# First sequence's queries and keys made between the read-out chunks of a two-layer kernel

**Profiler page.** How to read it: one execution, slowest core, us unless ns; L and a number is a source line. 1 busy time by engine, 2 the same in 40 slices (tenths; PEclk the granted TensorE clock), 3 DMA queues, 4 the chain that set the end, 5 groups by cost and what they waited for, 6 DMA issues and landing times.

```text
span 1033.0 us, 21444 instructions
## 1 busy us (share of the span) xinstructions
PE 955.5 (92%) x5656; PEld 746.2 (72%) x5656; DVE 812.1 (79%) x1838; ACT 558.7 (54%) x963; POOL 616.1 (60%) x726
## 2 busy tenths in 40 slices
PE   3786599999999999769999999999999999999998
PEld 2564467777777777558777778778778777777786
DVE  5886588888888888757968878788779689689664
ACT  0443266656565666446556546556555565565554
POOL 7220667676666666366555656665656565566665
PEclk9999699999999999879999999999999999999999
DMA  9000011111101011033343243343343344443532
GB/s 355 35 0 1 15 31 29 28 28 27 29 25 31 25 29 27 6 107 122 103 138 117 97 146 126 106 138 114 123 132 111 115 131 117 123 118 105 154 129 66
DMA packets 65005, 89.33 MB, mean 86 GB/s; under 512 B 13105, under 2 KB 31665, under 8 KB 64689
## 3 DMA queue, kind: packets, MB, share of 16 engines
q1 hardware_dynamic: 64944, 88.73, 27.7%
HBM read 77.15 MB, written 3.15 MB: 78 GB/s over the span
## 4 chain that ended last, share of the span: by engine, by line
PE 35%; POOL 29%; issue 23%; DVE 7%; ACT 2%; DMA 1%; DVEq 1%; POOLq 1%; SPq 0%; ACTq 0%
POOL PRX L468 9%; POOL WL L468 9%; POOL HID L468 9%; PE PS L864 3%; PE PT L887 3%; PE PB L902 3%; PE PT L889 2%; PE PA L685 2%; PE PB L916 2%; PE PS L852 1%; PE PA L686 1%; PE PA L687 1%; PE PS L853 1%; PE PS L866 1%; PE PB L906 1%
## 5 line engine op out<-in xcount | busy, mean ns | idle before, releaser
L1471 DVE TENSOR_TENSOR BUF<-PS,CWB 128x512 f32<-128x512 f32 x256 | 175.6, 686 | 104.2 <-ACT PS L627 59.7
L1476 DVE TENSOR_TENSOR BUF<-BUF,PT 128x512 f32<-128x512 f32 x264 | 181.4, 687 | 16.2 <-POOL WL L468 3.6
L627 ACT ACTIVATE PS<-PS 128x512 f32<-128x512 f32 x256 | 149.0, 582 | 75.2 <-PE PS L687 74.9
L468 POOL TENSOR_TENSOR WL<-BUF,WH 128x512 fp32r<-128x512 f32 x88 | 115.8, 1316 | 103.5 <-ACT WH L634 103.3
L468 POOL TENSOR_TENSOR PRX<-BUF,PRX 128x512 fp32r<-128x512 f32 x88 | 114.1, 1296 | 65.1 <-ACT PRX L634 65.0
L468 POOL TENSOR_TENSOR HID<-BUF,HID 128x512 fp32r<-128x512 f32 x88 | 113.9, 1294 | 58.3 <-ACT HID L634 57.5
L1263 DVE TENSOR_REDUCE MX<-PS 128x2 f32<-128x512 f32 (+1 forms) x192 | 128.3, 686 | 7.7 <-PE PS L853 5.5
L685 PE MATMUL PS<-YHI,GUH 128*128 (+1 forms) x264 | 105.1, 398 | 6.6 <-DVE BUF L1476 6.0
L567 ACT ACTIVATE BUF<-PT 128x1536 f32<-128x1536 f32 x64 | 93.0, 1453 | 31.5 <-PE PT L889 31.5
L686 PE MATMUL PS<-YLO,GUH 128*128 (+1 forms) x264 | 104.2, 395 | 0.0
L687 PE MATMUL PS<-YHI,GUL 128*128 (+1 forms) x264 | 104.1, 394 | 0.0
(11 more groups left out here) (272 smaller groups left out, 2364.9 us busy)
## 6 DMA issues: line engine op xcount, KB each, us to landing
CWB<-CWD SPq DMA_DIRECT2D x512, 128.0 KB, 2.8
YLO<-YHI SPq DMA_DIRECT2D x256, 32.0 KB, 1.8
GUW<-gu SPq DMA_DIRECT2D x1, 4224.0 KB, 16.0
WD<-wd SPq DMA_DIRECT2D x1, 2112.0 KB, 21.3
X<-x SPq DMA_DIRECT2D x4, 512.0 KB, 5.8
out<-X SPq DMA_DIRECT2D x8, 256.0 KB, 2.8
CWD<-VP SPq DMA_DIRECT2D x16, 64.0 KB, 2.1
W<-small SPq DMA_DIRECT2D x1, 960.0 KB, 7.8
```

The lines of the kernel that those rows point to most:

```text
L468: g.tensor_tensor(PRL[u % 3], PRF[u % 3], PRH[u % 3], ALU.subtract).then_inc(e_lo, 1)
L627: s.activation(EG[u % 3] if u < PAIRS else SHARED, EG[u % 3], ACT.Silu).then_inc(e_silu, 1)
L1471: v.tensor_tensor(SIL[u % 2], EG[u % 3], CW[u % SLOTS], ALU.mult).then_inc(e_act, 1)
L1476: v.tensor_tensor(PRF[u % 3], SIL[u % 2] if u < PAIRS else SHARED, EU[u % 3], ALU.mult).then_inc(e_prod, 1)
```

**Old kernel.**

| | before |
|---|---|
| time, median of 3 runs | 1034.29 us |
| the profiled execution, its own time / span | 1034.75 us / 1033.0 us |
| mean granted clock of TensorE | 0.979 of full speed |
| TensorE (PE) / its weight loads (PEld) busy | 955.5 us / 746.2 us |
| VectorE (DVE) / ScalarE (ACT) / GpSimd (POOL) busy | 812.1 / 558.7 / 616.1 us |
| read-out, from its first add to its last | 89.91 to 106.49 us of the span |
| attention, from its first scores | 120.14 us of the span on |

**Task.**

```python
x = x + _L0_attn_ref(_layernorm(x), w_qkv, w_o)      # softmax over an axis of length 1: values only
x = x + _L0_ffn_ref(_layernorm(x), ...)              # a scan over the 16 sequences, then
    h = tanh(einsum('tbi,oi->tbo', x, wo) + c_final @ uo.T + bo)     # the read-out
x = x + _L1_attn_ref(_layernorm(x), Wq, Wk, Wv, Wo)  # 16 heads of 8, causal:
    q = split_heads(x @ Wq) + pos ; k = split_heads(x @ Wk) + pos ; v = split_heads(x @ Wv)
    attn = softmax(where(causal_mask, -max, q @ k.T * 128 ** -0.5)) ; out = (attn @ v) @ Wo
x = x + _L1_ffn_ref(_layernorm(x), ...)              # 64 experts of width 64, 8 chosen per row, and a shared one
```

**Patch.** The read-out's chunks are unrolled and the first sequence's rows, queries, keys and values are made between them. For that the read-out writes its own buffer (OUTH, in BUF) where it shared ROT, the stacked queries and keys lie 512 columns further on in YHI, the masked halves (HM) lie in CWB, and the first sequence is turned and has its values made in a bank of its own (PSE). GpSimd's clearing is cut into pieces that follow the chunks. The means and variances of all 32 tiles, made at once before, are made for tiles 0 to 3, 4 to 15 and 16 to 31 (tile_variance), and so are the reciprocal deviations (rstd_tiles), the last 16 of them on GpSimd behind the whole of sequence 0. VectorE, which waited for the second of two powers ahead of sequence 1, there waits for the third.

```diff
-        QKS = [YHI[:, g * 512:(g + 1) * 512] for g in range(GROUPS)]
+        QKS = [YHI[:, 512 + g * 512:1024 + g * 512] for g in range(GROUPS)]
         QS = [QKS[g][:, 0:256] for g in range(GROUPS)]
-        Q2 = [YHI[:, 2048 + p * 256:2304 + p * 256] for p in range(2)]
-        HM = [YHI[:, 2560 + p * 512:3072 + p * 512] for p in range(2)]
-        TH = YHI[:, 3584:3840]
-        TL = YHI[:, 3840:4096]
+        Q2 = [YHI[:, 2560 + p * 256:2816 + p * 256] for p in range(2)]
+        HM = [CWB[:, p * 512:(p + 1) * 512].bitcast(F32R) for p in range(2)]
+        TH = YHI[:, 0:256]
+        TL = YHI[:, 256:512]
+        OUTH = [BUF[:, p * 512:(p + 1) * 512] for p in range(2)]
...
-        PBU, PAS = PB[:, 0:256], PA[:, 0:256]
+        PBU, PAS, PSE = PB[:, 0:256], PA[:, 0:256], PS[:, 1024:1280]
...
+        def x_bank(b):
+            return PSE if begins(b) else PAS
...
+                if begins(b):
+                    sp.wait_ge(k_zero, gr + 1)
...
-            pool.wait_ge(ro_mm, CHUNKS)
-            for gr in range(GROUPS):
-                g.memset(KM[gr].bitcast(F32), 0.0).then_inc(zeroed, 1)
-            g.memset(M2.bitcast(F32), 0.0).then_inc(zeroed, 1)
-            pool.wait_ge(ro_add, CHUNKS)
-            g.memset(VP[:, :], 0.0).then_inc(zeroed, 1)
-            pool.wait_ge(zeroed, 6)
-            for p in range(2):
-                g.memset(VPB[p][:, :, :, HD:HD + 1], 1.0).then_inc(zeroed, 1)
-            pool.wait_ge(t_var, 1)
-            g.tensor_scalar(RS[:, :], MV[:, TILES:], EPS, None, ALU.add).then_inc(t_rs, 1)
-            pool.wait_ge(t_rs, 1)
-            for cols in (slice(0, 4), slice(4, TILES)):
-                g.tensor_tensor(RS[:, cols], RS[:, cols], EPST[:, cols], ALU.pow).then_inc(t_rstd, 1)
...
+            def clear_keys(gr):
+                pool.wait_ge(ro_mm, 2 * gr + 2)
+                g.memset(KM[gr].bitcast(F32), 0.0).then_inc(k_zero, 1)
+            def clear_values(p):
+                g.memset(VP[:, p * 1024:(p + 1) * 1024], 0.0).then_inc(v_zero, 1)
+                pool.wait_ge(v_zero, 2 * p + 1)
+                g.memset(VPB[p][:, :, :, HD:HD + 1], 1.0).then_inc(v_zero, 1)
+            def rstd_tiles(k, cols):
+                pool.wait_ge(t_var, k + 1)
+                g.tensor_scalar(RS[:, cols], MV[:, TILES:][:, cols], EPS, None, ALU.add).then_inc(t_rs, 1)
+                pool.wait_ge(t_rs, k + 1)
+                g.tensor_tensor(RS[:, cols], RS[:, cols], EPST[:, cols], ALU.pow).then_inc(t_rstd, 1)
+            pool.wait_ge(cu_mm, 1)
+            clear_values(0)
+            rstd_tiles(0, slice(0, 4))
+            clear_keys(0)
+            clear_keys(1)
+            rstd_tiles(1, slice(4, 16))
+            q_k_stack(0, 0)
+            q_k_stack(0, 1)
+            clear_keys(2)
+            q_k_stack(0, 2)
+            clear_keys(3)
+            pool.wait_ge(ro_add, CHUNKS)
+            clear_values(1)
             sequence(0, False)
+            rstd_tiles(2, slice(16, TILES))
...
+            for i in range(5):
+                tanh_out(i)
             split_sequence(0)
+            tanh_out(5)
+            tanh_out(6)
             hi_slots(0, 0)
+            act.wait_ge(v_zero, 2)
             values(0, 0)
+            tanh_out(7)
             hi_slots(0, 1)
             hi_slots(0, 2)
+            act.wait_ge(v_zero, 4)
...
+                elif j == 2:
+                    pe.wait_ge(v_cp, 1)
...
+            read_out(0)
+            read_out(1)
+            turn_out(0)
+            read_out(2)
+            turn_out(1)
+            read_out(3)
+            turn_out(2)
+            read_out(4)
             transpose_sequence(0)
+            turn_out(3)
+            read_out(5)
+            turn_out(4)
             q_k(0, 0)
             values(0)
+            read_out(6)
+            turn_out(5)
             q_k(0, 1)
+            read_out(7)
+            turn_out(6)
             q_k(0, 2)
+            turn_out(7)
             scores_first(0, 0)
...
+            def tile_variance(a, b):
+                cht.settle()
+                mean_variance(v, cht.did, cht.settle, BN[:, a * 6:b * 6], MV[:, a:b], MV[:, TILES + a:TILES + b],
+                              NMR[:, a:b]).then_inc(t_var, 1)
...
+            dve.wait_ge(cu_cp, 1)
+            add_cell(0)
+            add_cell(1)
+            add_out(0)
+            add_cell(2)
+            out_stats(0)
+            tile_variance(0, 4)
+            add_out(1)
+            add_cell(3)
+            out_stats(1)
+            add_out(2)
+            add_cell(4)
+            out_stats(2)
+            dve.wait_ge(t_rstd, 1)
             norm_sequence(0)
+            add_out(3)
+            add_cell(5)
+            out_stats(3)
+            tile_variance(4, 16)
             lo_sequence(0)
-            for gr in range(3):
-                positions(0, gr)
+            add_out(4)
+            add_cell(6)
+            out_stats(4)
+            positions(0, 0)
+            add_out(5)
+            add_cell(7)
+            out_stats(5)
+            positions(0, 1)
+            add_out(6)
+            out_stats(6)
+            positions(0, 2)
+            add_out(7)
+            out_stats(7)
+            tile_variance(16, TILES)
+            dve.wait_ge(m_zero, 1)
             for bank in range(3):
                 maxima(0, 0, bank)
             negate_maxima(0, 0)
             sequence(0, 0, True, False)
-            dve.wait_ge(t_rstd, 2)
+            dve.wait_ge(t_rstd, 3)
```

More of the change, by code:

```diff
@@ L185, in two_layers @@
         t_norm, t_tr, t_hi, t_lo, v_mm, v_cp = (sem(n) for n in ("t_norm", "t_tr", "t_hi", "t_lo", "v_mm", "v_cp"))
-        zeroed = sem("zeroed")
+        k_zero, m_zero, v_zero = (sem(n) for n in ("k_zero", "m_zero", "v_zero"))
         km = [sem(f"km{g}") for g in range(GROUPS)]
@@ L381, in _ @@
                     g.tensor_tensor(wide[1][:, :, s, :], raw, wide[0][:, :, s, :], ALU.subtract).then_inc(qk_split, 1)
+            g.memset(M2.bitcast(F32), 0.0).then_inc(m_zero, 1)
             for c in range(CHUNKS):
@@ L453, in sequence @@
                         rest_experts(b * 512 + (gr - 1) * 256, 256)
-            for gr in range(3):
-                q_k_stack(0, gr)
+            def clear_keys(gr):
[23 more added lines that the diff above has]
+            clear_values(1)
             sequence(0, False)
+            rstd_tiles(2, slice(16, TILES))
             with pool.Fori(0, 7) as k:
@@ L524, in _, with tanh_out @@
             s.activation(CU, PB[:, 0:256], ACT.Copy).then_inc(cu_cp, 1)
[L525 to L530, removed]
+            def tanh_out(i):
+                act.wait_ge(ro_add, i + 1)
+                s.activation(OUTH[i % 2], OUTH[i % 2], ACT.Tanh, bias=VEC[:, 3:4]).then_inc(ro_tanh, 1)
             def split_sequence(b):
@@ L536, in split_sequence @@
                     act.wait_ge(qk_mm, GROUPS * b)
-                s.activation(TH, PAS, ACT.Copy).then_inc(t_hi, 1)
+                s.activation(TH, x_bank(b), ACT.Copy).then_inc(t_hi, 1)
             def values(b, par):
@@ L541, in values @@
                 s.activation(VPB[par][:, :, :, 0:HD],
-                             PAS.rearrange("p (t h d) -> p t h d", t=2, d=HD), ACT.Copy).then_inc(v_cp, 1)
+                             x_bank(b).rearrange("p (t h d) -> p t h d", t=2, d=HD), ACT.Copy).then_inc(v_cp, 1)
             def hi_slots(b, gr):
@@ L599, in exp_logits @@
                 s.activation(TURN, PA[:, :], ACT.Exp, scale=-1.0).then_inc(g_exp, 1)
-            act.wait_ge(zeroed, 8)
+            for i in range(5):
+                tanh_out(i)
             split_sequence(0)
+            tanh_out(5)
+            tanh_out(6)
             hi_slots(0, 0)
+            act.wait_ge(v_zero, 2)
             values(0, 0)
+            tanh_out(7)
             hi_slots(0, 1)
             hi_slots(0, 2)
+            act.wait_ge(v_zero, 4)
             sequence(0, 0, True, False)
@@ L760, in _, with read_out @@
             mm(PB[:, 0:256], w(UO), C, start=True, stop=True).then_inc(cu_mm, 1)
-            def read_out(i, p):
-                if isinstance(i, int) and i < 2:
+            def read_out(i):
+                if i < 2:
                     pe.wait_ge(cu_cp, 1)
@@ L767, in read_out, with turn_out @@
                 cols = ncols(i, CHUNK)
-                three(PAB[p][:, :], wh(WO), wl(WO), YHI[:, cols], YLO[:, cols], start=True, stop=True).then_inc(ro_mm, 1)
-            def turn_out(i, p):
+                three(PAB[i % 2][:, :], wh(WO), wl(WO), YHI[:, cols], YLO[:, cols], start=True, stop=True
+                      ).then_inc(ro_mm, 1)
+            def turn_out(i):
                 pe.wait_ge(ro_tanh, i + 1)
-                if not (isinstance(i, int) and i < 2):
+                if i >= 2:
                     pe.wait_ge(ro_x, i - 1)
                 for t in range(4):
-                    ins = nc.tensor.transpose(PS[:, p * 512 + t * 128:p * 512 + (t + 1) * 128],
```

(55 more changed lines are left out.)

**Predicted.** The prediction took one long chain to bound the kernel between read-out and attention. Earlier maxima, clock and new wait summed to -5.3 - 1.5 + 4.5 = -2.3 us, giving 1032.0 us, range 1027.5 to 1036.5 us.

**Outcome.** Slower: a run takes 0.66% more time than it did.

The changed kernel takes 1041.82 us (median of 8 runs, 1038.54 to 1045.41) where the kernel before takes 1035.78 us (8 runs, 1031.96 to 1038.71). The ratio is 1.0066, with a 95% interval of 1.005 to 1.0082: slower, by some 7 us. (The first three of the eight, on record with the prediction, have a median of 1034.29 us.) The forecast was 1032.0 us, with 1036.5 us as its upper end.

What follows compares the result with a forecast made beforehand.

Steps and rivals of the forecast that it cites:

- The new wait: At the head of sequence 1 VectorE waits for GpSimd's third power: held 5.2 us, costing 4.5 us.
- slack: Behind the wait at sequence 1, some slack was to take VectorE's hold from 5.2 us to 4.5 us.
- the forecast's slower case: Read-out waits double and TensorE's clock drops in the new wait, taking back 5 us or more: 1038 us; chance 0.06.
- The lead at the first scores: Between read-out and attention, the first maxima start near 116.1 instead of 121.4 us, 5.3 us earlier.
- waits in order: In the read-out, a chunk's transpose stands behind the first sequence's: 2.5 us added of the 7.6 us growth.
- the work put in: VectorE's added read-out work: three positions (0.69 us each), normalising and low part (about 1.0 us), two variances (about 2 us).
- From the last add to the maxima: On VectorE only the last statistics (about 0.9 us) and the variance of 16 tiles (about 1.1 us) remain.
- The clock: TensorE stays busier, so its half clock of 120 to 126 us should mostly vanish: 1.5 us gained.

**Why the prediction was wrong.**

The prediction was 1032.0 us, within 0.5% of the kernel before; the kernel became slower, 1041.82 against 1035.78 us, ratio 1.0066 (1.005 to 1.0082). The prediction set a lead of 6.8 us at the start of the attention (the first scores 5.3 us earlier, 1.5 us by the clock) against a new wait of 4.5 us. In the trace the lead was 2.15 us and the wait cost 6.3 us.

**The main cause.** GpSimd makes the reciprocal deviations of tiles 16 to 31 behind sequence 0, and VectorE waits for them at the head of sequence 1, though the first of them belongs to sequence 8. VectorE stands still for 5.85 us. With that power alone moved ahead of sequence 0, into idle time of GpSimd, the kernel took 1034.71 us, ratio 1.0002, 6.6 us less by the ratios. With that power alone made late in the kernel before, the time rose to 1040.57 us, ratio 1.0053. With the wait alone moved two sequences on and the power left late, it was 1034.10 us, ratio 0.9996. So it is VectorE's wait that costs, not the 3.2 us that GpSimd spends.

**The new wait: foreseen, and mis-sized.** The prediction named this wait, held VectorE 5.2 us by it and let it cost 4.5 us. The hold measured 5.85 us. The cost in the trace is 6.3 us: GpSimd's masking before it came 2.15 us earlier than in the kernel before, the next one 4.19 us later. By the runs it is 5.5 us (made late in the kernel before) to 6.6 us (moved ahead in the changed one). From the end of GpSimd's masking (143.65 us) to VectorE's next start (147.32 us) it is 3.67 us, where 3.2 us were taken for the power and its add: the gaps around them had been left out. No slack took any of it back, and TensorE, idle 4.87 us, went on at half clock (0.50 over 146 to 152 us). That fall of the clock stood only in the forecast's slower case, together with a doubling of the read-out's waits, for which it gave 1038 us; slower by over 0.5% had a chance of 0.06. Both came about, and the time was higher still.

**The lead at the first scores: the step that failed.** The prediction let the maxima of the first scores start 5.3 us earlier. They start 0.7 us earlier, at 120.68 for 121.40 us. Two terms were too small, the waits in the read-out above all.
- The read-out was to grow by 7.6 us, with 2.5 us of waits in order. It grew by 10.6 us (last add ending at 117.13 for 106.49 us), and VectorE waits in it for 1.64, 0.59, 3.77 and 0.22 us, 6.2 us in all; the remaining 4.4 us are the work put in, for which 5.1 us were forecast. The prediction had counted the transposes' place in TensorE's order as a short delay. It is a stop: TensorE is idle 3.94 us ahead of them, its clock is at half from 98 to 111 us, and it idles 2.02 us more ahead of the first queries, while the seventh chunk's product stands behind them. With the turning and the products of later chunks put ahead of the first sequence's work, the power being early too, the kernel took 1030.17 us, ratio 0.9957, against 1.0002 with the power alone, and the last add started 4.5 us sooner.
- From the last add to the maxima 2.0 us were forecast and 3.55 us measured. Two steps of the last variance take 0.72 and 1.44 us, where their like takes 0.17 us: 1.8 us more. With GpSimd's clearings moved from beside it the longer one took 0.17 us, but the kernel's time did not change (1035.6 us, ratio 0.9998, with the power early).

**The clock: the step that failed.** The half clock of 120 to 126 us was to vanish, mostly, and give 1.5 us. It lay over 107 to 126 us before and now lies over 98 to 111 and 118.5 to 125 us (0.50 in both). The masking of the first group came 1.02 us earlier, at 130.25 for 131.27 us, only 0.3 us more than the maxima's lead. The lead grows to 2.15 us only ahead of the fourth group's masking; what adds the last 1.1 us is open.

**The sum.** Forecast: -5.3 - 1.5 + 4.5 = -2.3 us. The trace: a lead of 2.15 us at the end of sequence 0, then 6.3 us lost, so 4.2 us later. Of the 6.5 us between them 4.65 us are the missing lead and 1.8 us the longer wait. The runs say about 7 us (1.0066 of 1035). The traced execution was the fastest of the eight (1038.54 us), and the others' extra 1 to 7 us were not traced: what makes them is open. Their mean clocks were 0.973 to 0.978 against 0.978. The half clock behind the wait may be a part of it: with the power made late in the kernel before, TensorE's stop of 4.48 us was followed by half clock for some 6.8 us, where in the changed kernel's trace it was back at full clock some 4 us after its stop, and the loss grew to 7.7 us.

That the change as a whole gains nothing even without the wait (ratio 1.0002) is the second finding: from the last add to the first maxima it was 14.9 us and is now 3.55 us, 11.4 us less, and the longer read-out takes 10.6 us of it back.

**What to carry to other kernels.**

Ahead of a loop, look at which data its first pass needs: a wait at its head for the last of several results cost its full length here, though the data were used many passes later. Moving the work into idle time gave 0.64% here, and moving the wait 0.70%. When the work of a next stage is put between the pieces of a running one, put it in an in-order queue behind the pieces that are already ready: the first sequence's transposes and products, standing ahead of ready chunks in TensorE's queue, cost 4.5 us in a read-out that had taken 17 us before. A stop of TensorE like those of 3.94 and 4.87 us here is to be priced twice, by its length and by the half clock behind it.

**What the runs showed of the hardware.**

- After idling 3.94 us in the read-out TensorE ran on at a granted clock of 0.50, a 512-column product in 0.78 and not 0.48 us, and after the 4.87 us behind VectorE's wait again. With the reordered read-out, whose stops up to 111 us are of 1.71 us at most, the clock stayed full there. The Trainium skill, page "TensorE: Matmul & The Clock Gate", section "What's actually happening", says that the gate has two levels, 1.2 and 2.4 GHz, and is set by how busy the engine has been recently. The changed kernel's trace agrees with the two levels: the stretches shown of it lie at 0.50 or 1.00.
- Two small operations of VectorE took far longer beside GpSimd's work. A tensor-scalar step on 128x16 took 1.44 us beside GpSimd's clearings (they ran 118.69 to 120.53 us, the step ended at 120.55), and 0.17 us with the clearings moved. A tensor-tensor step took 0.72 us beside GpSimd's subtraction of 0.73 us in both orders; that it is held by it wasn't tested by taking the subtraction away. The same step for 12 tiles, with GpSimd idle, took 0.18 us, and for 32 tiles beside a clearing, in the kernel before, 0.22 us. The Trainium skill, page "SBUF — State Buffer", section "SBUF: two separate sides", calls the port pair that VectorE and GpSimd share an exclusive lock, held for a whole instruction by whichever starts first, and not a split of bandwidth. The 1.44 us agree with a lock, but the step, begun at 119.11 us in the first clearing, was held through the second as well (119.58 to 120.53 us).
- GpSimd's power took 1.04 us for 4 columns, 2.30 us for 12 and 2.93 us for 16: by an estimate from these, some 0.16 us a column over a fixed part of about 0.4 us.
- A lead in the attention does not reach the end whole in each execution. With the power early, the profiled execution was 3.0 us ahead through the attention and 0.3 us ahead at the end, and the medians differ by less than 1 us. Some 1.1 us of it went at the end of the attention, the rest in the experts.
